# A slot table of a decoder layer rearranged: LN1 in place between the attentions, feed forward pieces around the value slots

## The chip, the core and the metric

One core of a Trainium2 chip runs the whole program in one launch. The metric is device time in microseconds; lower is better. TensorE (PE in the profile), VectorE (DVE), ScalarE (ACT), GpSimd (POOL) and SyncE (SP, which issues DMAs) each run their own instruction stream in order and meet through semaphores.

## What is computed

A pre-layernorm decoder layer on 8 batch elements of 512 tokens by 512 features. Each element is independent.

```python
def _layernorm(x, axis=-1, eps=1e-05):
    m = jnp.mean(x, axis=axis, keepdims=True)
    v = jnp.var(x, axis=axis, keepdims=True)
    return (x - m) / jnp.sqrt(v + eps)
# self attention: 16 heads of 32, q = k = v
p = jnp.einsum('bsd,ed->bse', x, Wv) + bv
scores = jnp.einsum('bhqd,bhkd->bhqk', p, p) / math.sqrt(dk)
out = jnp.einsum('bsd,ed->bse', softmax(scores) @ p, Wo) + bo
# cross attention: no projections; keys and values are halves of memory,
# key bias b, mask by seq_len
logits = einsum(query * dh ** -0.5, k_mem) + b + mask
# feed forward, weights int / 127, hidden 1536
h = silu(gate) * up
x = x + attn(LN(x)); x = x + xattn(memory, LN(x)); x = x + ffn(LN(x))
```

## The kernel before, in words

Tokens lie on partitions in four tiles of 128; the 16 heads form four groups of four. Activations are split in a float16 part and a float16 remainder ("lo"), and stacked along the contraction, so that one matmul has nearly the precision of three. For each attention a group of heads has 16 units, one per pair of head and tile, each a 128 by 512 score tile.

A unit is worked on twice. In a *maxima* step TensorE makes scores with queries on partitions into `score_a` (line 609) and VectorE takes the row maxima, `negmax` (934). In a *probs* step TensorE makes the scores again with keys on partitions into `score_b` (625), now with the maxima as an extra row of the contraction, and ScalarE takes exponentials into `probs` (785). Both buffers have two halves, so TensorE may be two units ahead of VectorE and of ScalarE. The maxima of a group become that row by a small transpose (`shift`, 615), a copy and a DMA. *values* (637, 643) multiplies four units' probabilities with the values; GpSimd then adds probabilities of two tiles, two passes after every second values step (1028), and *denom* (658) sums them on TensorE. In self attention VectorE inverts the denominators (`divide`, 940), GpSimd multiplies (1036), ScalarE makes the float16 part (`fold`, 814), GpSimd the remainder (1040), and `out_proj` (686) follows. In cross attention numbers are transposed back (`back_d`, `back_o`, 666, 674), divided on VectorE (945, 953) and added on GpSimd (1048).

LN1, LN2 and LN3 stand ahead of self attention, cross attention and feed forward: `stats` and aggregates on VectorE (886, 891), `rstd` on GpSimd, `scale` on VectorE (902), four transposes per tile on TensorE (`norm`, 570), a float16 part on ScalarE (750) and `norm_lo` on VectorE (910). LN1's scale reads `xin` and writes `xn`. `proj` (582), `proj_add`, `proj_t` (592) and `proj_lo` (923) make the stacked queries and keys of self attention, and `stack_proj` copies them by DMA (481). The feed forward has two halves of 256 tokens, each 12 `gate_up` pieces in two steps (703), then `down` (720); `silu` is a tanh on ScalarE (825) and two VectorE passes (976, 980), `hidden` a float16 part on ScalarE (830) and a remainder on GpSimd (1054).

All engines walk one list. `layout()` puts every step into a numbered slot; within a slot the kinds UNIT_MAX, UNIT, AFTER, OTHER, FFN follow each other, and each engine does its share of a step where it stands in the list. A batch element has 64 *self slots* (one unit of self attention each), 38 *middle slots* and 64 *cross slots*, 166 in a period. Self slot n of element b is n slots behind the start of its period. Maxima stand ahead of the probabilities by LEAD units (28). The feed forward of element b starts in self slot 19 of element b+1, one piece per slot, and skips slots with a projection or an LN transpose; LN3 of element b stands in self slots 12 to 19 of b+1, and LN1 and the projections of b+1 in the cross slots of b.

Everything that TensorE makes beside scores and values goes into three banks `work`. `Work` deals them out along the list: a claiming step takes the bank that was released longest ago in the list's order, whichever is free first on the chip, and TensorE waits for that release. Banks of `gate_up` are released by VectorE's second SiLU pass, of `proj_t` by `proj_lo`, of `back_d` by `back_r`.

## Time and profile before

| what | value |
|---|---|
| median of 3 runs | 1987.17 us (1986.63 to 1987.86) |
| the profiled execution, its own time | 1985.78 us |
| its span, first to last instruction | 1984.0 us |
| busy: PE, DVE, ACT, POOL | 1756.2, 1251.6, 907.3, 938.5 us |
| mean granted TensorE clock | 0.953 of full speed |

The span is 1.8 us shorter than the execution's own time, which stands 1.4 us under the median. The ends of matmuls are modelled, and consecutive ones overlap, so what one costs is read from the distance of starts. The granted clock has two levels here, 1.00 (2.4 GHz) and 0.50 (1.2 GHz).

### The profile page before, as it was taken

What the parts mean: (1) busy time and instruction counts of PE and PEld (TensorE: products, weight loads), DVE (VectorE), ACT (ScalarE), POOL (GpSimd) and SP (SyncE); (2) the same over time, 40 slices, a digit from 0 to 9 for tenths busy, and PEclk for the clock granted to TensorE, in tenths of its full rate; (3) what the DMA queues carried; (4) which work ended last, traced back from release to release, by engine and by line L of the source; (5) the groups of instructions that cost most, each with busy time, mean ns of one, the idle gap of its engine ahead of it and who ended that gap; (6) DMA issues with size and microseconds to landing.
All of it is one profiled execution on the core that took longest, in us unless ns stands there. A gap on an engine that the chain in (4) does not pass through costs nothing.

```text
span 1984.0 us, 34665 instructions
## 1 busy us (share of the span) xinstructions
PE 1756.2 (89%) x13632; PEld 873.2 (44%) x13632; DVE 1251.6 (63%) x2155; ACT 907.3 (46%) x1807; POOL 938.5 (47%) x714
## 2 busy tenths in 40 slices
PE   3876989999899998999989998999989999899869
PEld 2232326553355424553355533655345542555246
DVE  4746666486666766577664866658665776747433
ACT  1362555435553455524644255533555345542632
POOL 1152456534574256633655246642556426653632
PEclk9786999999999999999989999999989999999979
DMA  4543132112311033110421123110340104111000
GB/s 133 122 131 103 24 89 55 46 27 46 84 48 44 20 51 103 30 45 12 91 76 45 28 33 94 49 45 20 49 105 23 46 18 84 57 40 28 6 1 22
DMA packets 109396, 107.86 MB, mean 54 GB/s; under 512 B 38297, under 2 KB 87833, under 8 KB 108209
## 3 DMA queue, kind: packets, MB, share of 16 engines
q1 hardware_dynamic: 107186, 105.37, 21.8%
q8 instruction: 109, 1.79, 0.4%
q10 hardware_dynamic: 2048, 0.27, 0.1%
q14 instruction: 53, 0.43, 0.1%
HBM read 46.58 MB, written 8.41 MB: 28 GB/s over the span
## 4 chain that ended last, share of the span: by engine, by line
PE 59%; DVE 18%; POOL 10%; issue 4%; ACT 3%; DMA 3%; SPq 2%; POOLq 0%; ACTq 0%; DVEq 0%
PE work L703 10%; PE score_a L609 9%; POOL probs L1028 8%; DVE negmax L934 8%; PE work L720 8%; PE score_b L625 6%; PE attn L643 5%; PE attn L637 5%; PE work L658 5%; PE work L686 4%; PE work L582 4%; DVE bst L886 2%; DVE den L940 2%; DMA q_stack<-pqT 2%; PE work L570 2%
## 5 line engine op out<-in xcount | busy, mean ns | idle before, releaser
L934 DVE TENSOR_REDUCE negmax<-score_a 128x1 f32<-128x512 f32 x1024 | 674.2, 683 | 279.3 <-PE score_a L609 275.0
L1028 POOL TENSOR_TENSOR probs<-probs 128x1024 f32<-128x1024 f32 x256 | 599.3, 2363 | 529.7 <-PE attn L637 303.2
L785 ACT ACTIVATE probs<-score_b 128x512 f32<-128x512 f32 x1024 | 594.1, 597 | 551.7 <-PE score_b L625 545.7
L609 PE MATMUL score_a<-k_stack,q_stack 99*128 99x512 f16 (+1 forms) x1024 | 412.6, 404 | 121.7 <-DVE negmax L934 88.2
L625 PE MATMUL score_b<-q_stack,k_stack 100*128 100x512 f16 (+1 forms) x1024 | 398.8, 391 | 28.2 <-ACT probs L785 25.3
L609 PEld LDWEIGHTS score_a<-k_stack,q_stack 99*128 99x128 f16 (+1 forms) x1024 | 100.6, 98 | 381.8 <-DVE negmax L934 263.7
L1054 POOL TENSOR_TENSOR hid<-hraw,hid 128x256 f16<-128x256 f32 x192 | 135.1, 704 | 281.1 <-ACT hid L830 281.1
L703 PE MATMUL work<-x3T,wg 128*128 128x256 f16 x1536 | 204.0, 277 | 5.5 <-DVE x3T L910 5.5
L703 PE MATMUL work<-x3T,wu 128*128 128x256 f16 x1536 | 205.1, 277 | 0.0
L720 PE MATMUL work<-wd,hid 128*128 128x512 f16 x768 | 180.9, 379 | 0.5 <-DVE hraw L980 0.5
L703 PEld LDWEIGHTS work<-x3T,wu 128*128 128x128 f16 x1536 | 149.1, 99 | 61.8 <-issue 27.0
L703 PEld LDWEIGHTS work<-x3T,wg 128*128 128x128 f16 x1536 | 148.2, 99 | 63.4 <-issue 27.2
L976 DVE SCALAR_TENSOR_TENSOR th<-th,work 128x256 f32<-128x256 f32 x192 | 78.7, 410 | 137.7 <-ACT th L825 137.4
L830 ACT ACTIVATE hid<-hraw 128x256 f16<-128x256 f32 x192 | 79.6, 415 | 153.6 <-DVE hraw L980 153.6
L643 PE MATMUL attn<-probs,v_self 128*32 128x128 f32 x4096 | 149.8, 290 | 0.0
L658 PE MATMUL work<-probs,ones 128*32 128x512 f32 x1024 | 137.5, 609 | 11.5 <-POOL probs L1028 11.5
L625 PEld LDWEIGHTS score_b<-q_stack,k_stack 100*128 100x128 f16 (+1 forms) x1024 | 100.9, 99 | 103.0 <-ACT probs L785 45.7
L643 PEld LDWEIGHTS attn<-probs,v_self 128*32 128x32 f32 x4096 | 116.0, 141 | 53.5 <-issue 41.0
L637 PE MATMUL attn<-probs,v_ctx 128*32 128x512 f32 x1024 | 138.1, 612 | 1.0 <-ACT probs L785 1.0
L940 DVE RECIPROCAL den<-den 128x128 f32<-128x128 f32 x128 | 112.3, 919 | 35.0 <-ACT den L809 35.0
L720 PEld LDWEIGHTS work<-wd,hid 128*128 128x128 f16 x768 | 72.6, 98 | 92.8 <-issue 9.5
L582 PE MATMUL work<-wv,actT 128*128 128x512 f16 x384 | 103.9, 385 | 3.7 <-issue 3.7
(73 smaller groups left out, 1433.9 us busy)
## 6 DMA issues: line engine op xcount, KB each, us to landing
k_stack<-pqT SPq DMA_DIRECT2D x192, 128.0 KB
q_stack<-pqT SPq DMA_DIRECT2D x96, 128.0 KB
xin<-in_x SPq DMA_DIRECT2D x32, 256.0 KB, 5.1
res<-in_x SPq DMA_DIRECT2D x8, 1024.0 KB, 5.2
v_ctx<-in_ctx SPq DMA_DIRECT2D x8, 1024.0 KB, 6.2
keyT<-in_ctx_kT SPq DMA_DIRECT2D x32, 256.0 KB, 3.3
out<-res SPq DMA_DIRECT2D x32, 256.0 KB, 2.0
q_stack<-actT SPq DMA_DIRECT2D x96, 64.0 KB
```

Of the source, the lines that this page charges most:

```text
L582: last = nc.tensor.matmul(bank_of(key), actT[:, a, k, P * t:P * (t + 1)], wv[:, c, k, :], start=k == 0 and n == 0, stop=k == KD - 1 and n ...
L609: nc.tensor.matmul(score_a[:, n % 2, :], q_stack[0:K_MAX[x_], g, j, P * t:P * (t + 1)], k_stack[0:K_MAX[x_], g, j, :], start=True, stop=Tr ...
L625: nc.tensor.matmul(score_b[:, n % 2, :], k_stack[0:rows, g, j, P * kt:P * (kt + 1)], q_stack[0:rows, g, j, :], start=True, stop=True).then ...
L637: last = nc.tensor.matmul(attn[DH * j:DH * (j + 1), :], head_values(x_, kt, g, j), probs[:, kt, j, :], start=kt == 0, stop=kt == T - 1)
L643: last = nc.tensor.matmul(attn[DH * i:DH * (i + 1), P * j:P * (j + 1)], head_values(x_, kt, g, j), probs[:, kt, j, P * i:P * (i + 1)], sta ...
L658: last = nc.tensor.matmul(bank_of(key)[DH * i:DH * (i + 1), :], ones[:], summed, start=half == 0, stop=half == 1)
L703: last = nc.tensor.matmul(bank_of(key)[:, HALF * half:HALF * (half + 1)], wt[:, k, P * m:P * (m + 1)], x3T[:, a, k, :], start=k == 0 and a ...
L720: last = nc.tensor.matmul(bank_of(key), hid[:, a, m, P * tt:P * (tt + 1)], wd[:, m, :], start=m == 0 and a == 0, stop=m == MH - 1 and a == 1)
L785: nc.scalar.activation(probs[:, kt, j, :], score_b[:, n % 2, :], ACT.Exp, scale=(1.0 / (SP_ * SP_ * DH ** 0.5), 1.0 / CA_SCORE)[x_]).then_ ...
L934: nc.vector.tensor_reduce(negmax[:, g % 2, T * j + t:T * j + t + 1], score_a[:, n % 2, :], AX_X, ALU.max, negate=True).then_inc(max_done, 1)
L940: nc.vector.reciprocal(den[:, P * q:P * (q + 1)], den[:, P * q:P * (q + 1)]).then_inc(inverted, 1)
L1028: nc.gpsimd.tensor_tensor(probs[:, kt, j:j + 2], probs[:, kt - 1, j:j + 2], probs[:, kt, j:j + 2], ALU.add).then_inc(sums, 1)
```

## The change

No instruction is added or taken away, and only LN1's scale touches other memory: it now writes over `xin` (`normalized`), so it no longer shares two buffers `xn` with LN2, and the next load of `xin` waits for LN1's transposes. The rest moves steps between slots:

- LEAD of self attention 28 to 22. The maxima of the next element start at cross slot 42 instead of 36 and end at self slot 41 instead of 35. Cross attention's stay where they are.
- In self attention, reciprocals and fold two slots later; the output projection at 33 instead of 31 slots behind a group's start for groups 0 and 1 (four slots), for groups 2 and 3 at 33 and 34 (two slots).
- LN1: statistics in middle slots 2, 4, 6, 8 instead of cross slots 0 and 1, scales in middle slots 11, 14, 17, 20 instead of cross slots 3 to 8, transposes in cross slots 10 to 13. The projections start in cross slot 14 instead of 9, `proj_lo` stands right behind the maxima of its slot, and the first stack is loaded in slot 33 instead of 28.
- LN3: statistics and aggregates in two halves, self slots 13 and 15, instead of 12 and 13.
- Feed forward pieces also skip slots with a values step. The last piece moves from cross slot 1 to 7, the last gate-up step of the first half from self slot 51 to 60.

```diff
--- before.py
+++ after.py
@@ -45,10 +45,12 @@
 
 MID = 38
 PERIOD = 2 * PHASE + MID
-LEAD = 28
+LEAD = {SA: 22, CA: 28}
 Q_LAST_TILE = (1, 2, 3)
 LAG = 2
-NORM2 = 40
+LATE = 4
+OUT_AT = 33
+PROJ_AT = 14
 FIRST_FFN = 19
 
 
@@ -82,10 +84,18 @@
 def max_slot(b, x, i):
 
     if x == SA:
-        return sa_slot(b, i - LEAD)
-    if i >= LEAD:
-        return ca_slot(b, i - LEAD)
-    return mid_slot(b, MID - PHASE // 2 + i)
+        return sa_slot(b, i - LEAD[SA])
+    return ca_slot(b, i - LEAD[CA] - (LATE if i < LEAD[CA] else 0))
+
+
+def out_slot(g, k):
+
+
+    return OUT_AT + (k if g < 2 else k // 2)
+
+
+def norm2_slot(g):
+    return out_slot(g, KD - 1) + 6
 
 
 def ffn_pieces(b):
@@ -134,15 +144,16 @@
                 put(at + 23, AFTER, ("den_copy", b, x, g))
                 if x == SA:
                     for q in range(T):
-                        put(at + 24 + q // 2, OTHER, ("divide", b, g, q))
-                    put(at + 27, OTHER, ("fold", b, g))
+                        put(at + 26 + q // 2, OTHER, ("divide", b, g, q))
+                    put(at + 29, OTHER, ("fold", b, g))
                     for k in range(KD):
-                        put(at + 31 + k, OTHER, ("out_proj", b, g, k))
-                    put(at + 35, OTHER, ("out_add", b, g))
-                    put(at + 36, OTHER, ("stats", 2, b, g), ("rstd", 2, b, (g,)))
-                    put(at + 38, OTHER, ("scale", 2, b, g))
-                    put(at + NORM2, OTHER, ("norm", 2, b, g))
-                    put(at + NORM2 + 1, OTHER, ("norm_lo", 2, b, g))
+                        put(at + out_slot(g, k), OTHER, ("out_proj", b, g, k))
+                    done = at + out_slot(g, KD - 1) + 1
+                    put(done, OTHER, ("out_add", b, g))
+                    put(done + 1, OTHER, ("stats", 2, b, g), ("rstd", 2, b, (g,)))
+                    put(done + 3, OTHER, ("scale", 2, b, g))
+                    put(at + norm2_slot(g), OTHER, ("norm", 2, b, g))
+                    put(at + norm2_slot(g) + 1, OTHER, ("norm_lo", 2, b, g))
                 else:
                     put(at + 25, OTHER, ("back_d", b, g))
                     put(at + 26, OTHER, ("back_r", b, g), ("back_o", b, g))
@@ -150,45 +161,46 @@
 
         if b > 0:
             put(sa_slot(b, 3), OTHER, ("load_v", b))
-            put(sa_slot(b, 11), OTHER, ("load_x", b))
+            put(sa_slot(b, 12), OTHER, ("load_x", b))
             for t in range(T):
                 put(sa_slot(b, (21, 22, 28, 36)[t]), OTHER, ("add_bo", b, t))
         if b + 1 < B:
-            put(sa_slot(b, 30), OTHER, ("load_ordered", b + 1))
+            put(sa_slot(b, 5), OTHER, ("load_ordered", b + 1))
         for g in range(G):
             put(sa_slot(b, 6 + 8 * g), OTHER, ("keys", b, g))
             put(sa_slot(b, UNITS * (g + 1) + 1), AFTER, ("stack_keys", b, g))
 
         for part, tile in enumerate(Q_LAST_TILE):
             for g in range(G):
-                at = sa_slot(b, max(UNITS * tile + NORM2 + 2, UNITS * (g + 1) + 1))
+                at = sa_slot(b, max(UNITS * tile + norm2_slot(tile) + 2, UNITS * (g + 1) + 1))
                 put(at, AFTER, ("queries", b, part, g))
 
         if b + 1 < B:
             for t in range(T):
-                put(ca_slot(b, t // 2), OTHER, ("stats", 1, b + 1, t))
-            put(ca_slot(b, 1), OTHER, ("rstd", 1, b + 1, (0, 1, 2, 3)))
+                put(mid_slot(b, 2 + 2 * t), OTHER, ("stats", 1, b + 1, t))
+            put(mid_slot(b, 9), OTHER, ("rstd", 1, b + 1, (0, 1, 2, 3)))
             for t in range(T):
-                put(ca_slot(b, (3, 4, 7, 8)[t]), OTHER, ("scale", 1, b + 1, t))
-                put(ca_slot(b, (6, 7, 9, 10)[t]), OTHER, ("norm", 1, b + 1, t))
-                put(ca_slot(b, (7, 8, 10, 11)[t]), OTHER, ("norm_lo", 1, b + 1, t))
-                at = ca_slot(b, 9 + KD * t)
+                put(mid_slot(b, 11 + 3 * t), OTHER, ("scale", 1, b + 1, t))
+                put(ca_slot(b, 10 + t), OTHER, ("norm", 1, b + 1, t))
+                put(ca_slot(b, 11 + t), OTHER, ("norm_lo", 1, b + 1, t))
+                at = ca_slot(b, PROJ_AT + KD * t)
                 for k in range(KD):
                     put(at + k, OTHER, ("proj", b + 1, t, k))
                 put(at + KD, OTHER, ("proj_add", b + 1, t))
                 put(at + KD + 1, OTHER, ("proj_t", b + 1, t))
-                put(at + KD + 2, OTHER, ("proj_lo", b + 1, t))
+                put(at + KD + 2, UNIT, ("proj_lo", b + 1, t))
             for g in range(G):
-                put(max(ca_slot(b, 28), ca_slot(b, UNITS * (g + 1) + 1)), AFTER, ("stack_proj", b + 1, g))
-
-        at = ca_slot(b, UNITS * 3 + 28)
-        for t in range(T):
-            put(at + t // 2, OTHER, ("stats", 3, b, t))
-        put(at + 1, OTHER, ("rstd", 3, b, (0, 1, 2, 3)))
+                at = max(PROJ_AT + KD * T + 3, UNITS * (g + 1) + 1)
+                put(ca_slot(b, at), AFTER, ("stack_proj", b + 1, g))
+
+        at = ca_slot(b, UNITS * 3 + 29)
+        for half in (0, 1):
+            put(at + 2 * half, OTHER, ("stats", 3, b, 2 * half), ("stats", 3, b, 2 * half + 1),
+                ("rstd", 3, b, (2 * half, 2 * half + 1)))
         for t in (0, 1):
-            put(at + 3 + t, OTHER, ("scale", 3, b, t))
-            put(at + 5 + t, OTHER, ("norm", 3, b, t))
-            put(at + 6 + t, OTHER, ("norm_lo", 3, b, t))
+            put(at + 2 + t, OTHER, ("scale", 3, b, t))
+            put(at + 4 + t, OTHER, ("norm", 3, b, t))
+            put(at + 5 + t, OTHER, ("norm_lo", 3, b, t))
 
     for c in range(MH):
         put(sa_slot(0, 3 + 7 * c), OTHER, ("weights", c))
@@ -197,7 +209,7 @@
     for b in range(B):
         slot = sa_slot(b + 1, FIRST_FFN)
         for piece in ffn_pieces(b):
-            while any(s[0] in ("out_proj", "proj", "norm") for s in slots.get(slot, ([],) * 5)[OTHER]):
+            while any(s[0] in ("out_proj", "proj", "norm", "values") for kind in slots.get(slot, ()) for s in kind):
                 slot += 1
             for later, step in piece:
                 put(slot + later, FFN if later == 0 else OTHER, step)
@@ -435,7 +447,13 @@
 
         def rstd_count(ln, b, tile):
 
-            return 3 * (T * b + tile + 1) if ln == 2 else 2 * (b + 1)
+            if ln == 2:
+                return 3 * (T * b + tile + 1)
+            return 2 * (2 * b + tile // 2 + 1) if ln == 3 else 2 * (b + 1)
+
+        def normalized(ln, t):
+
+            return xin[:, t, :] if ln == 1 else xn[:, t % 2 + 2 * (ln == 3), :]
 
         def head_values(x_, kt, g, j):
 
@@ -493,7 +511,7 @@
                     sp.dma_start(res1[:], x[b].rearrange("(t p) d -> p t d", p=P)).then_inc(x_in, 16)
                 elif kind == "load_ordered":
                     b = step[1]
-                    sp.wait_ge(normed[1], T * b)
+                    sp.wait_ge(norm_t[1], T * b)
                     load_ordered(b)
                 elif kind == "load_v":
                     b = step[1]
@@ -568,7 +586,7 @@
                     bank = bank_of(step)
                     for k in range(KD):
                         last = nc.tensor.transpose(bank[:, P * k:P * (k + 1)],
-                                                   xn[:, t % 2 + 2 * (ln == 3), P * k:P * (k + 1)], ident[:])
+                                                   normalized(ln, t)[:, P * k:P * (k + 1)], ident[:])
                     last.then_inc(norm_t[ln], 1)
                 elif kind == "proj":
                     _, b, t, k = step
@@ -892,9 +910,9 @@
                 elif kind == "scale":
                     _, ln, b, t = step
                     dve.wait_ge(rstd[ln], rstd_count(ln, b, t))
-                    if t >= 2:
+                    if ln != 1 and t >= 2:
                         dve.wait_ge(norm_t[ln], T * b + t - 1)
-                    src, dst = (xin, res1, res2)[ln - 1][:, t, :], xn[:, t % 2 + 2 * (ln == 3), :]
+                    src, dst = (xin, res1, res2)[ln - 1][:, t, :], normalized(ln, t)
                     if ln == 2:
 
                         src = src.rearrange("p (g j d) -> p g j d", g=G, j=HG)
```

**ScalarE at the end of element 3's self slots**, around the fold of group 2 (line 814, in the changed file 832): before,

```order
L809 ACTIVATE den<-work 128x512
L785 ACTIVATE probs<-score_b 128x512
L750 ACTIVATE actT<-work 128x4x128
L785 ACTIVATE probs<-score_b 128x512 x3
L814 ACTIVATE actT<-attn_div 128x4x4x32
L785 ACTIVATE probs<-score_b 128x512 x4
L800 ACTIVATE attn_raw<-attn 128x512
L825 ACTIVATE th<-work 128x256
```

and with the change:

```order
L848 ACTIVATE hid<-hraw 128x256
L803 ACTIVATE probs<-score_b 128x512 x3
L832 ACTIVATE actT<-attn_div 128x4x4x32
L843 ACTIVATE th<-work 128x256
L803 ACTIVATE probs<-score_b 128x512
L848 ACTIVATE hid<-hraw 128x256
L768 ACTIVATE x3T<-work 128x4x128 x2
L803 ACTIVATE probs<-score_b 128x512
L818 ACTIVATE attn_raw<-attn 128x512
```

The tanh (`th`) of the last gate-up piece and the two LN3 copies (`x3T`) now stand right behind the fold; before, only exponentials did.

**VectorE at LN3 of element 2**, from the maxima of self slot 12 on: before,

```order
L934 TENSOR_REDUCE negmax<-score_a 128x1
L886 BN_STATS bst<-res 128x6 x2
L934 TENSOR_REDUCE negmax<-score_a 128x1
L886 BN_STATS bst<-res 128x6 x2
L891 BN_AGGR mv<-bst 128x2 x4
L934 TENSOR_REDUCE negmax<-score_a 128x1
L967 SCALAR_TENSOR_TENSOR pqT<-keyT,pqT 128x512
L934 TENSOR_REDUCE negmax<-score_a 128x1
L902 TENSOR_SCALAR xn<-res,mv,rs 128x512
```

and with the change:

```order
L952 TENSOR_REDUCE negmax<-score_a 128x1 x2
L904 BN_STATS bst<-res 128x6 x2
L909 BN_AGGR mv<-bst 128x2 x2
L952 TENSOR_REDUCE negmax<-score_a 128x1
L985 SCALAR_TENSOR_TENSOR pqT<-keyT,pqT 128x512
L952 TENSOR_REDUCE negmax<-score_a 128x1
L904 BN_STATS bst<-res 128x6 x2
L909 BN_AGGR mv<-bst 128x2 x2
L920 TENSOR_SCALAR xn<-res,mv,rs 128x512
L952 TENSOR_REDUCE negmax<-score_a 128x1
```

One maxima pass moved ahead of the first statistics, and the second statistics moved behind the keys and one more.

**TensorE at the first transposed queries of element 4** (`v_self` read, line 592, now 610): before,

```order
L625 MATMUL score_b<-q_stack,k_stack 128x512
L592 MATMUL work<-ident,v_self 128x128 x4
L582 MATMUL work<-wv,actT 128x512 x3
L609 MATMUL score_a<-k_stack,q_stack 128x512
L625 MATMUL score_b<-q_stack,k_stack 128x512
L582 MATMUL work<-wv,actT 128x512 x3
L609 MATMUL score_a<-k_stack,q_stack 128x512
L625 MATMUL score_b<-q_stack,k_stack 128x512
```

and with the change:

```order
L643 MATMUL score_b<-q_stack,k_stack 128x512
L676 MATMUL work<-probs,ones 32x512 x4
L610 MATMUL work<-ident,v_self 128x128 x4
L600 MATMUL work<-wv,actT 128x512 x3
L627 MATMUL score_a<-k_stack,q_stack 128x512
L643 MATMUL score_b<-q_stack,k_stack 128x512
L633 MATMUL work<-ident,negmax 16x128
L600 MATMUL work<-wv,actT 128x512 x3
L627 MATMUL score_a<-k_stack,q_stack 128x512
L643 MATMUL score_b<-q_stack,k_stack 128x512
```

The small transpose of the maxima (`negmax`) now stands one projection step and one unit behind it.

## Rows read from the trace of the kernel before

**Rows 1.** Stretches, fourth period: length; busy PE, PEld, DVE, ACT, POOL; clock, DMA, GB/s

```profile
761.70:768.50 6.80, 5.11 (x41) 2.71 (x42) 4.74 (x12) 1.86 (x4) 2.28 (x3) 0.50 0.64 212
768.60:826.70 58.10, 54.81 (x579) 33.93 (x577) 36.63 (x62) 32.62 (x71) 40.49 (x32) 1.00 0.17 43
864.09:870.90 6.81, 5.87 (x25) 3.74 (x26) 4.95 (x10) 2.01 (x5) 4.39 (x5) 0.50 0.23 51
sum 233.97, PE 215.12 PEld 108.83 DVE 155.59 ACT 110.44 POOL 117.22; mean PE 30.73 PEld 15.55 DVE 22.23 ACT 15.78 POOL 16.75
```

**Rows 2.** The waits of TensorE in that period: us in total, times, longest

```profile
PE score_a L609 <- DVE negmax L934: 10.0, 10, 3.3
PE score_b L625 <- ACT probs L785: 1.5, 1, 1.5
```

**Rows 3.** Timeline of PE at LN3: start, us, engine, line, operation, [idle before <-releaser]

```profile
761.04 0.39 PE L609 MATMUL score_a<-k_stack,q_stack 96*128 96x512 f16 x1 [3.33 <-DVE negmax L934]
763.22 0.61 PE L609 MATMUL score_a<-k_stack,q_stack 96*128 96x512 f16 x1 [1.57 <-DVE negmax L934]
```

**Rows 4.** Timeline of DVE at the same place

```profile
759.11 1.29 DVE L886 BATCH_NORM_STATS2 bst<-res 128x6 f32<-128x512 f32 x2 [2.45 <-POOL res L1048]
```

**Rows 5.** Sums, fold and hidden remainders: timelines of POOL and ACT, page part 5

```profile
837.65 4.65 POOL L1028 TENSOR_TENSOR probs<-probs 128x1024 f32<-128x1024 f32 x2 [6.40 <-PE attn L643]
843.55 0.63 ACT L814 ACTIVATE actT<-attn_div 128x512 f16<-128x512 f32 x1 [2.25 <-POOL attn_div L1036]
L1054 POOL TENSOR_TENSOR hid<-hraw,hid 128x256 f16<-128x256 f32 x192 | 135.1, 704 | 281.1 <-ACT hid L830 281.1
```

**Rows 6.** Timeline of PE at the last gate-up of a half

```profile
828.18 0.66 PE L570 MATMUL work<-ident,xn 128*128 128x128 f32 x4 [1.49 <-DVE hraw L980]
828.98 1.11 PE L643 MATMUL attn<-probs,v_self 128*32 128x128 f32 x32
```

**Rows 7.** Timelines of PE and DVE in the middle slots, at group 3's reciprocals

```profile
858.26 0.60 PE L570 MATMUL work<-ident,xn 128*128 128x128 f32 x4
858.70 0.38 PE L609 MATMUL score_a<-k_stack,q_stack 99*128 99x512 f16 x1
858.92 1.04 PE L703 MATMUL work<-x3T,wg 128*128 128x256 f16 x8
859.79 0.38 PE L609 MATMUL score_a<-k_stack,q_stack 99*128 99x512 f16 x1
862.21 0.39 PE L609 MATMUL score_a<-k_stack,q_stack 99*128 99x512 f16 x1 [1.17 <-DVE negmax L934]
865.03 0.61 PE L609 MATMUL score_a<-k_stack,q_stack 99*128 99x512 f16 x1 [1.55 <-DVE negmax L934]
865.43 1.92 PE L703 MATMUL work<-x3T,wu 128*128 128x256 f16 x8
859.07 1.75 DVE L940 RECIPROCAL den<-den 128x128 f32<-128x128 f32 x2
```

**Rows 8.** LN1 in the cross slots: timelines of PE, DVE and POOL, source view of L902

```profile
902.96 0.38 PE L609 MATMUL score_a<-k_stack,q_stack 99*128 99x512 f16 x1 [0.72 <-DVE negmax L934]
912.46 0.63 PE L570 MATMUL work<-ident,xn 128*128 128x128 f32 x4 [0.61 <-DVE xn L902]
909.94 2.38 DVE L902 TENSOR_SCALAR xn<-xin,mv,rs 128x512 f32<-128x512 f32 x1
909.69 4.84 POOL L1028 TENSOR_TENSOR probs<-probs 128x1024 f32<-128x1024 f32 x2 [6.08 <-PE attn L637]
L902 DVE TENSOR_SCALAR xn<-xin,mv,rs x32: 534/539/2380, 12.0 to 1610.7; 128x512 f32<-128x512 f32 x32
```

**Rows 9.** Transposed queries of tile 0: timelines of PE and DVE

```profile
917.78 0.60 PE L592 MATMUL work<-ident,v_self 128*128 128x128 f32 x4
919.89 0.68 DVE L923 SCALAR_TENSOR_TENSOR pqT<-work,pqT 128x512 f16<-128x512 f32 x1
```

**Rows 10.** Timeline of PE at the next element's first maxima

```profile
948.49 0.39 PE L609 MATMUL score_a<-k_stack,q_stack 96*128 96x512 f16 x1 [1.68 <-DMA q_stack<-pqT]
```

## The prediction

> **What bounds the kernel now.** I read the fourth period of the program (742 to 976 us, its slots of batch element 3), since periods 1 to 7 repeat each other. Stretch sums first: TensorE is busy 215.1 of 234.0 us, VectorE 155.6, GpSimd 117.2, ScalarE 110.4 [rows 1]. The edit adds no work to TensorE, so what it can win is the 18.9 us per period in which TensorE waits, and what those waits cost in clock. Two stretches ran at 0.50 of the full clock, that is at the lower of its two levels (1.2 of 2.4 GHz): one behind the waits of 3.33 and 1.57 us at LN3, one behind those of 1.17 and 1.55 us at the reciprocals of group 3. The 58 us between them hold waits of 0.91 and 1.49 us and stayed at 1.00 [rows 1, 3, 7]. The waits view says who ends the idle: VectorE's maxima in ten of the waits, 10.0 us, and ScalarE's exponentials in one of 1.5 us [rows 2]. A maxima pass of TensorE may run two ahead of VectorE, an exponential likewise, so every wait below is a queue of VectorE, ScalarE or GpSimd that has fallen two units behind.
>
> **The sum, place by place, per period.** Each price is the new wait minus the old one; new waits come from walking the new queue order with the old durations. A TensorE step starts the next one 0.22 us later for maxima or scores, 0.66 for a transposed tile with its maxima, 0.87 for half a gate-up piece [rows 7], 1.1 for values [rows 6].
>
> LN3 statistics. VectorE's statistics wait until 759.11 for GpSimd's residual, and the maxima pass queued behind them holds TensorE 3.33, then 1.57 us [rows 3, 4]. One slot later, one more maxima pass gets ahead. From 759.11 on VectorE then does 1.3 us of statistics, two small aggregates and a maxima pass, which reads as many elements as a statistics pass and is put at the same 0.6: TensorE resumes near 761.3 after a wait of 3.1 us, and waits 0.7 for the next. That is 1.1 us less, and I add 0.8 for LN3's scales and remainders, which no longer stand behind four statistics: gain 1.9, between 0 (the wait only moves) and 4.9.
>
> Reciprocals two slots later (groups 0 to 2). One pair takes 1.75 us [rows 7]. In group 0, self slots 26 to 28 give VectorE some 6 us of work beside 3.9 of TensorE: a wait of 1.0 again, not 0.9. In group 1 ScalarE's fold blocks the exponentials as before, since it waits for two GpSimd sums and the product either way: 1.7 instead of 1.5 [rows 2]. Together +0.4 (-1.5 to +1.5).
>
> The bank behind the fold of group 2. This is the term that decides. Before, the second LN3 transpose waits 1.49 us for the bank of the last gate-up [rows 6]; nothing waits at the fold of group 2, because only down pieces stand there. Now the last SiLU of the half stands in self slot 61 right behind that fold in ScalarE's queue, and the first down piece of self slot 63 takes this very bank. The fold starts 5.9 us after GpSimd's sums start [rows 5]; a hidden remainder that now precedes the product adds 0.7, and the fold itself takes 0.6 [rows 5]; tanh and two VectorE passes I put at 1.2, since together they held TensorE 1.49 us behind a single transpose [rows 6]. The bank is free 8.4 us after the values of self slot 57. TensorE is there after a transpose (0.7), two gate-up halves (2.2), values (1.3), two transposes (1.1) and a score pass: 5.5. New wait 2.9, less 1.49: +1.4. Its ends: -1.5 if the bank is free in time, +2.5 if more GpSimd work gets in front.
>
> LN1 in the middle slots. Statistics and scales, 0.6 and 0.54 us each [rows 4, 8], some 4.8 us in all, land where VectorE already has a maxima pass per slot, half a SiLU and the 3.5 us of reciprocals. Around those, waits of about 1.25 and 1.65 replace 1.17 and 1.55 [rows 7]; in middle slots 17 to 25, with two scales and a statistics pass, I get three waits of 0.5 to 0.9 more where there is 0.6 now. +1.2 (0 to +4).
>
> LN1 out of cross slots 0 to 10. The waits of 0.72 and 0.61 us go [rows 8]; down pieces fill these slots instead, and VectorE is light there. -1.3 (0 to -2).
>
> The projections. The transposed queries of tile 0 went from TensorE (917.78) to VectorE's remainder (end 920.57) in 2.8 us [rows 9]. Now group 2's small transpose of the maxima takes that bank 1.5 us behind (cross slots 19 and 20, nothing but a projection step and one unit between): wait 1.3. The last projection takes the bank of the reciprocal column in its own slot: 0.4. +1.7 (0 to +2.5).
>
> The stack. TensorE waits 1.68 us for the stacked queries of the next element [rows 10]. The load starts five slots later, is needed six later, behind two denominators: wait gone. But cross slots 36 to 41 lose their maxima, so denominator step 1 comes 3.7 us behind the values, where the sums before it take 4.65 [rows 5]: wait 1.0 or a little more. -0.5 (-1.7 to +0.5).
>
> These make +1.0 us per period, +7.0 over seven. Clock: an unbroken wait of 2.9 us in a dense stretch is more than the 1.17 and 1.55 that were followed by 6.8 us at half clock, in which a gate-up half took 1.92 instead of 1.04 us [rows 1, 7]. I take 3.4 us at half clock, a loss of 1.7, seven times: +11.9 (ends 0 and 24). Edges: element 0 has six lone maxima passes less ahead of its first score, 0.6 each, and denser slots later, -3.5; the halved LN3 statistics save 1.3 once in the tail. -4.8 (0 to -8). Sum: 1985.8 + 7.0 + 11.9 - 4.8 = 1999.9 for an execution like the profiled one, which stood 1.4 us under the median: **2001 us**.
>
> A rule that speaks against the change: scales beside GpSimd. All 32 LN1 scales take 534 to 539 ns but the longest 2380, and in this period that one (909.94) stood beside GpSimd's sums, which run from 909.69 [rows 8]. In the middle slots the scales meet GpSimd's product, fold and hidden passes instead. The Trainium skill (GPSIMD Engine Reference, section 1, Specifications) says that VectorE and GpSimd share their SBUF interfaces, with contention when a VectorE instruction runs in a 2-port mode; by that rule these scales and not the maxima would be held. The trace agrees; what it would cost here is rival C, worked out from rows.
>
> **Rivals.** A: the bank of group 2 is free in time. For it: today's fold leaves TensorE just unblocked, and waits elsewhere let queues catch up. Against it: the 5.9 us of the chain stand in the rows. It decides if TensorE needs over 8.4 us from values to claim, where I count 5.5. Then 2.9 + 1.7 us go, seven times: 2001 - 32 = 1969; with the middle's 1.2 gone too, 1961. This is the faster side.
> B: the wait comes but the clock holds: 2001 - 12 = 1989, no change that can be told (0.2%, about 4 us, is what a measurement of this kernel can tell). For it: the wait may fall so that neither part of it suffices, as the 1.49 us did not.
> C: the scales are held. Four of them, each by a GpSimd pass of 0.7 us [rows 5], in a stretch where VectorE decides: 2.8 us in seven periods, 2001 + 20 = 2021. For it the 2380 ns; against it, that a scale which starts first is not held.
>
> **Chances.** Forecast (new wait, lower clock behind it; 1991 to 2014) 0.42, A 0.32, B 0.16, C 0.10. Faster 0.32, same 0.16, slower 0.52. The forecast is the likeliest, so its time stands. Range: A reaches down to 1961, C up to 2021; leaving out the tail of each gives 1963 to 2017. The forecast's own range is 1991 to 2014.
>
> **What would show it.** In the new profile, TensorE waits 2 to 3.5 us on the first down piece for VectorE's product of the last gate-up, seven times, with half clock behind. LN3's first wait stays near 3 us, the second falls under 1. The small transpose waits about 1.3 us for the remainder of the queries. The stack's wait is gone, and denominators wait about 1 us for GpSimd. No wait on maxima in cross slots 3 to 10; three small ones in middle slots 17 to 25. I am wrong if the down piece does not wait, if the clock holds behind it, or if the LN3 waits vanish.

## The result, and the profile after

The changed kernel took 1972.47 us (median of 4 runs, 1971.31 to 1976.02) where the kernel before took 1987.51 (4 runs, 1986.63 to 1990.09): a ratio of 0.9925, interval [0.9908, 0.9942]. It is faster by 15 us (0.75%), where 2001 us, 14 us slower, was forecast. The waits went nearly where the prediction put them. The time at half clock did not.

The page's head and its busy times, after (the profiled execution took 1972.14 us):

```profile
span 1970.3 us, 34665 instructions
PE 1748.3 (89%) x13632; PEld 873.5 (44%) x13632; DVE 1237.5 (63%) x2155; ACT 906.1 (46%) x1807; POOL 948.8 (48%) x730
```

GpSimd (POOL) executes 730 instructions here and 714 before: the second half of LN3's statistics brings two small GpSimd passes per batch element more, under 1 us together, so the change does add work, if little.

The waits view of TensorE, after, some of its rows (who ended the wait; us in total, times, longest):

```profile
PE score_a L627 <- DVE negmax L952: 77.8, 102, 3.1
PE work L738 <- DVE hraw L998: 22.0, 8, 3.1
PE work L676 <- POOL probs L1046: 17.0, 25, 4.0
PE work L633 <- DVE pqT L941: 8.6, 7, 1.2
PE work L610 <- DVE v_self L935: 6.2, 8, 0.8
```

The second of these rows is the term that the prediction called decisive, the first down piece behind the fold of group 2. This is its chain in the fourth period (batch element 3), in the timelines of PE, ACT, POOL and DVE (start, us, engine, line, operation, idle before and who ended it). Line numbers of the kernel after are 18 higher than before in this part.

```profile
828.26 0.38 PE L643 MATMUL score_b<-q_stack,k_stack 97*128 97x512 f16 x1
831.72 2.55 PE L738 MATMUL work<-wd,hid 128*128 128x512 f16 x11 [3.07 <-DVE hraw L998]
```

```profile
829.85 0.63 ACT L832 ACTIVATE actT<-attn_div 128x512 f16<-128x512 f32 x1 [3.02 <-POOL attn_div L1054]
830.38 0.36 ACT L843 ACTIVATE th<-work 128x256 f32<-128x256 f32 x1
```

```profile
823.27 4.70 POOL L1046 TENSOR_TENSOR probs<-probs 128x1024 f32<-128x1024 f32 x2
827.93 0.67 POOL L1072 TENSOR_TENSOR hid<-hraw,hid 128x256 f16<-128x256 f32 x1
828.56 1.26 POOL L1054 TENSOR_TENSOR attn_div<-attn_raw,den 128x512 f32<-128x512 f32 x1
```

```profile
831.24 0.42 DVE L998 SCALAR_TENSOR_TENSOR hraw<-th,work 128x256 f32<-128x256 f32 x1
```

In order of time: GpSimd's two sums, a hidden remainder and the product come first; ScalarE's fold waits 3.02 us for the product; the tanh of the last SiLU stands behind the fold; VectorE's product releases the bank, and TensorE, which had waited since 828.65, starts. Forecast was a wait of 2.9 us, and 3.07 came. It takes the place of the 1.49 us of [rows 6].

LN3, the middle slots and the new waits of the projections, after, in the timeline of PE; they answer to [rows 3], [rows 7], [rows 9] and [rows 10]:

```profile
755.79 0.61 PE L627 MATMUL score_a<-k_stack,q_stack 96*128 96x512 f16 x1 [3.07 <-DVE negmax L952]
756.99 0.61 PE L627 MATMUL score_a<-k_stack,q_stack 96*128 96x512 f16 x1 [0.16 <-DVE negmax L952]
...
853.80 0.39 PE L627 MATMUL score_a<-k_stack,q_stack 99*128 99x512 f16 x1 [1.01 <-DVE negmax L952]
856.52 0.38 PE L627 MATMUL score_a<-k_stack,q_stack 99*128 99x512 f16 x1 [1.46 <-DVE negmax L952]
...
916.98 0.28 PE L633 MATMUL work<-ident,negmax 128*16 128x128 f32 x1 [1.23 <-DVE pqT L941]
936.03 0.63 PE L610 MATMUL work<-ident,v_self 128*128 128x128 f32 x4 [0.82 <-DVE v_self L935]
943.37 1.06 PE L676 MATMUL work<-probs,ones 128*32 128x512 f32 x8 [0.87 <-POOL probs L1046]
```

Now the clock, in the windows view of the same stretches (length; busy PE, PEld, DVE, ACT, POOL; clock, DMA, GB/s):

```profile
755.33:762.16 6.83, 6.20 (x45) 3.51 (x46) 5.88 (x13) 2.06 (x4) 4.33 (x5) 0.50 0.77 242
762.16:850.00 87.84, 81.74 (x826) 46.98 (x825) 54.00 (x92) 43.51 (x91) 54.17 (x45) 1.00 0.13 34
850.00:870.00 20.00, 16.68 (x121) 11.19 (x119) 19.77 (x40) 3.76 (x10) 7.72 (x11) 1.00 0.13 34
```

The second window holds the new wait of 3.07 us, and the clock stayed at 1.00. So it did behind the middle pair of waits, where [rows 1] shows 6.81 us at 0.50. This is the surprise: an unbroken wait of 3 us was let pass in this period, though not in all, and the old stretch behind the middle pair was gone.

**Two sums per kernel.** For what follows I add, of each trace, TensorE's waits of over 0.15 us per period, which is W (the timeline of PE, mean of the periods of batch elements 1 to 6), and the time at clock 0.50 in the periods of elements 1 to 7, which is H. Before: W 17.72, H 78.5. After: W 18.38, H 51.2. While the clock is at half, about half of that time is lost, so 7 W + H/2 should account for a kernel. It does so to some 14 us: over all 17 programs of this study, whose spans differ by 91 us, the span less 7 W less H/2 stays between 1809 and 1823 us. That is good enough for the large differences, not for one of a few us. From before to after: waits +4.6 us, clock -13.7 us, edges -3.8 us (start of element 0's self slots 70.9 to 67.2, its period 203.9 to 205.7, what follows element 7's last score pass 91.8 to 90.0). Sum -12.9; the spans differ by 13.7.

**How far one trace goes.** W and H are read from one execution of each program, and the granted clock differs between executions of one program. The mean clock of the four executions of the kernel after is 0.960, 0.959, 0.959 and 0.956; in 39 executions of the kernel before it lies between 0.949 and 0.958, with a mean of 0.953. Twice the part that is missing to 1, times the span, is the time at half clock in the whole execution (0.953 and 1984.0 us give 186 us; the trace has 184.6). So the time at half clock of one program moves by some 16 us in four executions and by 36 us in 39. The large waits repeat (LN3's first, the middle pair, the first down piece: to 0.02 us), small ones do not, and the difference in W between before and after, 0.66, is as large as that between traces of the kernel before with another start: W is 17.7, 18.0 and 18.4 in before, e13 and e14, and 18.4, 18.4 and 18.5 in after, e8 and e15. So the +4.6 us of waits is good to some 4 us.

### The profile page after: what moved, and what is told of

It reads as the page before. It is cut to its first block, busy times and chain, and to the rows that moved or that the text cites. A ratio compares the mean times of both kernels' runs of the same rounds, so it can differ in the third digit from the quotient of the medians.

```text
span 1970.3 us, 34665 instructions
## 1 busy us (share of the span) xinstructions
PE 1748.3 (89%) x13632; PEld 873.5 (44%) x13632; DVE 1237.5 (63%) x2155; ACT 906.1 (46%) x1807; POOL 948.8 (48%) x730
## 4 chain that ended last, share of the span: by engine, by line
PE 58%; DVE 21%; POOL 10%; ACT 4%; issue 4%; DMA 2%; SPq 1%; DVEq 0%; POOLq 0%; ACTq 0%
PE score_a L627 9%; PE work L738 9%; DVE negmax L952 8%; POOL probs L1046 8%; PE score_b L643 7%; PE work L721 6%; PE attn L655 6%; PE attn L661 5%; PE work L704 5%; PE work L676 5%; PE work L600 5%; DVE den L958 4%; DVE hraw L998 2%; DVE th L994 2%; PE work L588 1%
## 5 line engine op out<-in xcount | busy, mean ns | idle before, releaser
L952 DVE TENSOR_REDUCE negmax<-score_a 128x1 f32<-128x512 f32 x1024 | 682.3, 685 | 381.1 <-PE score_a L627 375.2
L738 PE MATMUL work<-wd,hid 128*128 128x512 f16 x768 | 188.7, 391 | 22.0 <-DVE hraw L998 22.0
L721 PE MATMUL work<-x3T,wu 128*128 128x256 f16 x1536 | 200.3, 273 | 0.0
```

The lines of the kernel that those rows point to most:

```text
L721: last = nc.tensor.matmul(bank_of(key)[:, HALF * half:HALF * (half + 1)], wt[:, k, P * m:P * (m + 1)], x3T[:, a, k, :], start=k == 0 and a ...
L738: last = nc.tensor.matmul(bank_of(key), hid[:, a, m, P * tt:P * (tt + 1)], wd[:, m, :], start=m == 0 and a == 0, stop=m == MH - 1 and a == 1)
L952: nc.vector.tensor_reduce(negmax[:, g % 2, T * j + t:T * j + t + 1], score_a[:, n % 2, :], AX_X, ALU.max, negate=True).then_inc(max_done, 1)
```

## The experiments

Medians and intervals are against the kernel before on the same chip (medians of 1986.0 to 1989.2 us there).

**e1, the wait behind the fold.** The kernel after, with the fold of group 2 one slot later, so that the last SiLU's tanh stands ahead of it:

```diff
-                    put(at + 29, OTHER, ("fold", b, g))
+                    put(at + (30 if g == 2 else 29), OTHER, ("fold", b, g))
```

> The changed kernel, with the fold of group 2 one slot later, so that ScalarE does the last tanh of the first half ahead of it. Theory 1 (waits add up, and the bank wait of 3.07 us is one of them): the wait of the down piece for its bank goes in all seven periods, and the half clock behind it where there is one: 7 x 3.07 = 21 us and about 4 us of clock, 1972 - 25 = 1947, between 1944 and 1953. Theory 2 (the engine that is late stays late, so the wait reappears at the next step that needs ScalarE or GpSimd, the values or the output projection): 1965 to 1972, with a new wait of 2 us or more between middle slots 0 and 6.

Measured: 1947.12 us, ratio 0.9798 [0.9784, 0.9813], W 16.3, H 37.5. In the timelines of ACT and PE the fold still waits for GpSimd, but TensorE waits little behind it any longer:

```profile
822.73 0.63 ACT L832 ACTIVATE actT<-attn_div 128x512 f16<-128x512 f32 x1 [1.67 <-POOL attn_div L1054]
```

```profile
821.77 2.76 PE L738 MATMUL work<-wd,hid 128*128 128x512 f16 x12 [0.26 <-DVE hraw L998]
825.17 1.11 PE L661 MATMUL attn<-probs,v_self 128*32 128x128 f32 x32 [0.64 <-ACT probs L803]
```

The 3.07 us became 0.26 and 0.64. The prediction's mechanism for this wait is right; moving one operation by one slot is worth 25 us.

**e2, LN1's statistics and scales back in cross slots 0 to 8.** The kernel after, except:

```diff
-                put(mid_slot(b, 2 + 2 * t), OTHER, ("stats", 1, b + 1, t))
-            put(mid_slot(b, 9), OTHER, ("rstd", 1, b + 1, (0, 1, 2, 3)))
+                put(ca_slot(b, t // 2), OTHER, ("stats", 1, b + 1, t))
+            put(ca_slot(b, 1), OTHER, ("rstd", 1, b + 1, (0, 1, 2, 3)))
-                put(mid_slot(b, 11 + 3 * t), OTHER, ("scale", 1, b + 1, t))
+                put(ca_slot(b, (3, 4, 7, 8)[t]), OTHER, ("scale", 1, b + 1, t))
```

> The changed kernel, with LN1's statistics and scales back in cross slots 0 to 8, where the down pieces now stand. Theory 1 (LN1 costs VectorE the same wherever it stands; only a dense stretch of TensorE hides it, and cross slots 0 to 8 are dense now): the waits of middle slots 17 to 25 (1.4 us in all) go and nothing comes in the cross slots: 5 to 10 us faster than the changed kernel, 1962 to 1967. Theory 2 (the move of LN1 is what won): the waits of 1.9 us per period of the kernel before come back, 13 us, 1985. Between the two, if the scale beside GpSimd's sums (2.38 us before) comes back: about 1972.

Measured: 1957.14 us, 0.9853 [0.9836, 0.987], W 16.6, H 51.2. The middle waits fell to 0.53 and 1.04 us, and nothing came back in the cross slots, where down pieces now give TensorE work beside VectorE's statistics. Moving LN1's statistics and scales costs the change 15 us, more than theory 1 expected. The scale of 2.38 us did not come back either, as the source view of L920 shows:

```profile
L920 DVE TENSOR_SCALAR xin<-xin,mv,rs x32: 536/539/547, 12.0 to 1582.4; 128x512 f32<-128x512 f32 x32
```

**e3, feed-forward pieces back in the slots with values.**

```diff
-            while any(s[0] in ("out_proj", "proj", "norm", "values") for kind in slots.get(slot, ()) for s in kind):
+            while any(s[0] in ("out_proj", "proj", "norm") for s in slots.get(slot, ([],) * 5)[OTHER]):
```

> The changed kernel, with feed forward pieces in the slots with a values step again. Theory 1 (sum of waits): the bank wait of 3.07 us goes, since the last gate-up no longer stands behind a fold, and some 1.5 us of other bank waits return: 1961 to 1972. Theory 2 (the even spread of the pieces is what won, by keeping TensorE dense and its clock up): 1980 to 1990, with more stretches at half clock than the 11 of the changed kernel.

Measured: 1955.87 us, 0.9845 [0.983, 0.9859], W 14.8, H 71.7. The bank wait of 3.07 us is gone, since the last SiLU of the half no longer stands behind that fold; a wait of 2.24 us in middle slot 14 and more half clock are the price. As it stands in the change, leaving out the slots with values costs 17 us.

**e4, LN3's two halves alone, in the kernel before.** The diff is the part of the change on LN3 and nothing else.

> The kernel before, with LN3's statistics in two halves one slot later, and nothing else. Theory 1: the waits at LN3 shrink from 5.7 to 3.7 us in seven periods: 14 us, and the half clock behind them gets shorter in some: 1987.5 - 14 to 18 = 1969 to 1974; this part alone would be the whole gain of the change. Theory 2 (VectorE is late there anyway and the wait moves into the following slots): 1984 to 1988.

Measured: 1973.77 us, 0.9935 [0.9919, 0.9951], W 16.4, H 71.7. The two waits of [rows 3] became 3.16 and 0.45 us. This part alone gives 12 of the 15 us; the rest of the change nets to some 3 us.

**e5, e1 and e2 together**, to see whether the prices add up.

> Both single repairs in one kernel: the fold of group 2 one slot later, and LN1's statistics and scales back in the cross slots. Theory 1 (each wait is a place of its own, the prices add up): 1972.5 - 25.4 - 15.3 = 1932 us (1927 to 1937); the waits of 3.07 us (first down piece) and of 1.01 us (middle slot 13) are both gone or under 0.6, and the sum of TensorE's waits per period is near 14.5 us. Theory 2 (the two draw on the same slack of VectorE and ScalarE around the middle slots, the gain of one holds part of the other): 1940 to 1947, with a wait of 1 us or more somewhere in middle slots 0 to 16 that neither single repair had.

Measured: 1937.39 us, 0.9748 [0.9734, 0.9763], W 14.4, H 40.9. The waits add up to 0.1 us (14.5 expected). The time is 5 us over: H is 40.9 us, where e1 has 37.5 in spite of the larger waits. The new wait that theory 2 needed isn't there.

**e6, the reciprocals two slots later, alone**, in the kernel before:

```diff
-                        put(at + 24 + q // 2, OTHER, ("divide", b, g, q))
-                    put(at + 27, OTHER, ("fold", b, g))
+                        put(at + 26 + q // 2, OTHER, ("divide", b, g, q))
+                    put(at + 29, OTHER, ("fold", b, g))
...
-                        put(at + 31 + k, OTHER, ("out_proj", b, g, k))
+                        put(at + 33 + k, OTHER, ("out_proj", b, g, k))
```

(out_add, LN2's steps and the queries' loads follow two slots later too.)

> The kernel before with only the reciprocals, folds, output projections and LN2 two slots later. The prediction's term was +0.4 us per period, so 1989 us (beside 1986 of the kernel before on this chip). Theory 1, as the kernel after shows it (1.49 us on ScalarE's exponentials became 0.94, the two waits in the middle slots 1.17 and 1.55 became 1.01 and 1.46): -0.7 us per period, 1981 us (1977 to 1985), and the half-clock stretches behind the waits of the middle slots are still there. Theory 2 (this part alone takes away the half clock in the middle slots, four stretches of 6.8 us): 1981 - 14 = 1967 us (1964 to 1973).

Measured: 2002.45 us, 1.0075 [1.006, 1.009]: slower, which neither theory had. W is only 18.1, but H 122.9. The middle slots in the timeline of PE, and the windows view of the stretch behind them:

```profile
865.12 0.39 PE L609 MATMUL score_a<-k_stack,q_stack 99*128 99x512 f16 x1 [1.25 <-DVE negmax L934]
868.88 0.61 PE L609 MATMUL score_a<-k_stack,q_stack 99*128 99x512 f16 x1 [2.49 <-DMA q_stack<-actT]
...
890.72 0.39 PE L609 MATMUL score_a<-k_stack,q_stack 99*128 99x512 f16 x1 [1.96 <-DMA q_stack<-actT]
```

```profile
867.50:874.50 7.00, 5.62 (x24) 3.55 (x25) 4.54 (x9) 2.12 (x5) 4.30 (x5) 0.51 0.24 52
```

The cross attention's queries of tiles 2 and 3 come late over DMA. Half clock follows each of the two places in all seven periods, 6.8 us behind the first and 3.4 behind the second.

**e12, the same with its companions.** Besides e6's edit: output projections of groups 2 and 3 two to a slot, self maxima led by 22 units, `LATE` as in the change, and LN1's scale in place, but in its old slots. Parts of the edit, beside the kernel before:

```diff
-LEAD = 28
+LEAD = {SA: 22, CA: 28}
+LATE = 4
+    return OUT_AT + (k if g < 2 else k // 2)
```

> Of the change only the reciprocals, folds and output projections two slots later, with the output projections of groups 2 and 3 two to a slot, the self maxima led by 22 units and the cross maxima begun four slots earlier (LN1 in place, but at its old slots); LN3, LN1's slots, projections and feed-forward slots as before. Beside e6 (2002.5 us), which has the two slots alone. Theory 1 (the pairs and the earlier maxima are what keeps the queries of tiles 2 and 3 from being late, the two DMA waits of 2.48 and 2.14 us per period in e6): both waits are gone, 1972.5 - 16.6 (feed forward) - 15.3 (LN1) + 13.7 (LN3) = 1954 us, less up to 12 for the projections: 1942 to 1956. Theory 2 (the wait for those queries is only taken over by VectorE's maxima): 1975 us or more, and over 2 us of waits in middle slots 13 to 15.

Measured: 1973.56 us, 0.9922 [0.9907, 0.9938], W 16.5, H 88.7. Both DMA waits are gone, as theory 1 says, and the time is 29 us under e6: the companions pay for the two slots twice over. The time is 18 us over theory 1's upper end. Most of that is in the waits that e10 shows.

**e7, the residual between the sums.** LN3's statistics wait for GpSimd's last residual, which stands behind two sums of the next element's values [rows 4]. As e5, and GpSimd does the second of those sums after the residual:

```diff
-                    for j in (0, 2):
+                    for j in (0,) if b > 0 and (x_, g, kt) == (SA, 0, 1) else (0, 2):
...
+                    if g == G - 1 and b + 1 < B:
+                        nc.gpsimd.tensor_tensor(probs[:, 1, 2:4], probs[:, 0, 2:4],
+                                                probs[:, 1, 2:4], ALU.add).then_inc(sums, 1)
```

> As e5, and GpSimd adds the last residual of the cross attention before the second of the two sums of the next element's first values, no longer behind both (2.33 us each). Theory 1: VectorE's LN3 statistics start when that residual is done, which is when the product is there (0.7 us after the first sum ends): 1.6 us earlier. TensorE's wait of 3.05 us in self slot 16 falls to about 1.5, 7 x 1.6 = 11 us; if its half-clock stretch (3.4 us, costs 1.7) goes with it, 12 us more: e5 less 11 to less 23 us. Theory 2: the wait only moves, since VectorE's scales or remainders of LN3 and the sum that is now late are next: e5 less 0 to less 4 us, with a new wait of over 1 us in self slots 17 to 24.

Measured: 1921.88 us, 0.967 [0.9654, 0.9686], W 13.3, H 20.5. The timeline of POOL shows the residual ahead of the second sum:

```profile
732.81 2.35 POOL L1046 TENSOR_TENSOR probs<-probs 128x1024 f32<-128x1024 f32 x1 [4.03 <-PE attn L661]
735.89 1.29 POOL L1066 TENSOR_TENSOR res<-res,attn_div 128x512 f32<-128x512 f32 x1 [0.73 <-DVE attn_div L971]
737.14 2.35 POOL L1070 TENSOR_TENSOR probs<-probs 128x1024 f32<-128x1024 f32 x1
```

LN3's waits of 3.06 and 0.41 us became 1.52 and 0.72. Half clock stands behind them in four of seven periods, no longer in all. 15.5 us less than e5.

**e9, the projections one slot earlier.** As e7, with `PROJ_AT = 13` for 14.

> As e7, with LN1's value projections of the next element begun one cross slot earlier (13, not 14). Theory 1: the small transpose of the maxima in cross slot 20 finds its bank, whose remainder on VectorE is now one slot ahead: the wait of 1.23 us goes, and half of it comes back at the third projection, which then stands right behind the release of its bank (0.3 to 0.7 us). -0.7 us per period, e7 less 5 us (less 10 to 0): 1917 us. Theory 2 (the wait only moves, since all three banks stay in use in cross slots 19 to 26): e7 to within 2 us, with waits of 1.2 us together in cross slots 20 to 23.

Measured: 1909.60 us, 0.9607 [0.959, 0.9624], W 11.6, H 13.7. This is the fastest version found. The small transpose no longer waits for VectorE's queries (the row L633 <- DVE pqT is absent), and neither does the last transpose of the values. The expectation had half of the first come back and did not have the second. The waits view of PE:

```profile
PE score_a L627 <- DVE negmax L952: 56.7, 88, 1.8
PE work L676 <- POOL probs L1046: 17.4, 26, 4.0
PE work L738 <- DVE hraw L998: 2.3, 8, 0.5
```

**e10, feed-forward pieces in the slots with values, on top of e7**, with the fold of group 2 where the change puts it.

> As e7, but feed-forward pieces are back in the slots with values, and the fold of group 2 where the change puts it. Asks whether leaving the slots with values out is worth anything once its bank wait is repaired. By the prices so far: e3 (1955.9) less 15.3 (LN1 back, e2) less 15.6 (residual, e7 against e5) = 1925 us, that is e7 + 3 (1918 to 1932): worth little. If the dense slots cost VectorE more than that (e3's wait of 2.24 us in middle slot 14 stays over 1.8 us and brings half clock in every period): 1933 us or more.

Measured: 1963.38 us, 0.9873 [0.9858, 0.9887], W 15.6, H 81.9. That is 38 us over the sum of single prices, the study's largest miss. The timeline of PE in cross slots 2 to 4, and the windows view behind them:

```profile
886.25 0.39 PE L627 MATMUL score_a<-k_stack,q_stack 99*128 99x512 f16 x1 [1.18 <-DVE negmax L952]
886.48 0.38 PE L643 MATMUL score_b<-q_stack,k_stack 100*128 100x512 f16 x1
888.53 0.59 PE L627 MATMUL score_a<-k_stack,q_stack 99*128 99x512 f16 x1 [1.67 <-DVE negmax L952]
```

```profile
887.03:893.85 6.82, 5.32 (x17) 1.22 (x18) 4.80 (x12) 2.18 (x5) 1.22 (x2) 0.50 0.00 1
```

There are no down pieces between these maxima any more: TensorE has two matmuls of 0.4 us per slot, and LN1's statistics and maxima keep VectorE longer than that. The pair of waits in six periods (2.8 us each, 17 us) and half of the 41 us at half clock behind it make 37 of the 38 us. So in these runs LN1 in the cross slots is cheap only with feed-forward pieces beside it, which is what leaving out the slots with values brings; the change does that and moves LN1 away as well, and pays twice. e12 has the same waits of 1.18 and 1.66 us in six periods, 17 us, with 27 us at half clock behind them: more than its excess.

**e11, the projections back at cross slot 9 on top of e10**, with the stack's load at 28.

> As e10, and the projections back at cross slot 9, LN1's transposes at 6 to 10, the stack's load at 28 (without e10's filling of the slots with values there is no bank for this). The prediction's two terms: projections +1.7 us and stack -0.5 us per period for the change, as measured in the kernel after +2.3 (1.23, 0.29 and 0.82) and -0.5. Theory 1: undone, -1.8 us per period, e10 less 13 us (less 8 to less 18), TensorE waits again 1.8 us for the stack's load and no longer 0.86 for GpSimd's sums. Theory 2 (the earlier projections meet the small transpose at the same place, and the bank waits come back in another slot): e10 to within 4 us, with the 1.8 us of the load on top of 1 us or more in cross slots 20 to 22.

Measured: 1938.70 us, 0.975 [0.9735, 0.9764], W 14.5, H 41.0: e10 less 25 us. The 2.34 us of cross slots 20, 26 and 31 went, 0.8 us came back at LN1's transposes and in cross slot 30, and H fell by 41 us, so a later place for the projections is dear in this setting. But the wait for the stack's load did not return, and GpSimd's 0.86 us stayed. The later load is not what removed the one and brought the other: e11 and e12 load as early as the kernel before. Of e12's parts, the shorter lead of the self maxima is the one that touches these slots; that it is the cause is argued, not shown.

**e8, the kernel after, begun later.** Ahead of the last projection of element 0:

```diff
+                    if (b, t, k) == (0, 3, 0):
+                        for _again in range(8):
+                            nc.tensor.matmul(bank_of(key), actT[:, 0, 0, P * t:P * (t + 1)], wv[:, 0, 0, :],
+                                             start=True, stop=True)
```

> The kernel after, with eight needless matmuls ahead of the last projection of element 0 (3.4 us at the clock of that stretch; their result is overwritten), nothing else changed. Asks whether the half clock behind a wait hangs on the wait alone. If it hangs on where the wait falls in the run as a whole: the same waits to 0.1 us each, but the half-clock stretches stand behind other waits and in other periods than in the kernel after (there: behind self slot 63 in five of seven periods), and the time is 1976 us plus or minus 1.7 us for each stretch more or less (1966 to 1986). If the kind of wait alone decides, the same stretches in the same periods and 1975 to 1977 us.

Measured: 1974.95 us, 0.9937 [0.9922, 0.9951]; element 0's self slots start 2.2 us later. W is 18.40 beside 18.38, and H 68.3 beside 51.2. In the windows view, the period that kept its clock behind the new wait lost it here:

```profile
752.90:759.72 6.82, 6.24 (x45) 3.54 (x46) 5.87 (x13) 2.10 (x4) 4.33 (x5) 0.50 0.83 245
827.99:834.82 6.83, 5.59 (x20) 1.96 (x24) 2.73 (x5) 2.64 (x7) 1.82 (x2) 0.50 0.45 120
```

So the same waits in the same order bring half clock in other periods. That the later start did it is not shown: the four executions of e8 have mean clocks of 0.958, 0.958, 0.962 and 0.961, which is on average no more half clock than in the four of the kernel after (159 us beside 164 in the whole execution).

**e13, e14, e15, the kernel before with 8 and with 16 such matmuls, the kernel after with 16.** The clock is where the prediction failed, so is the change's clock gain a property of its waits, or of one start or one execution?

> The kernel before with the eight needless matmuls of e8. Asks whether the half clock that the change took away is a property of its waits. Theory 1 (the size of the waits in one place counts, the start only shifts which periods show it): the pair of waits in middle slots 11 and 12 (1.17 and 1.55 us) is again followed by half clock in three to six of seven periods, half-clock time in periods 1 to 7 is 70 to 90 us (78.5 in the kernel before), and the time is 1986 to 1994 us. Theory 2 (chance of the start): half-clock time may fall to 50 to 65 us, and the time to 1975 to 1983 us, by the start alone.

> The kernel before with sixteen needless matmuls. Theory 1: half-clock time 70 to 90 us and 1988 to 1996 us, half clock behind the pair in the middle slots in three periods or more. Theory 2: like e13, anything from 50 to 90 us, and not the same as e13.

> The kernel after with sixteen needless matmuls. Theory 1: no half clock behind the middle pair (1.01 and 1.46 us) in six of seven periods or all, half-clock time 45 to 70 us (51.2 in the kernel after, 68.3 in e8), 1974 to 1983 us. Theory 2: half clock behind the middle pair in three periods or more, and 80 us or more of it in all, 1985 us or more.

Measured: 1987.46 us (0.9996 [0.9982, 1.001]), 1987.87 (0.9996 [0.9985, 1.0007]) and 1978.60 (0.9943 [0.9925, 0.9961]). H over the three starts:

| | H, us | periods with half clock behind the middle pair | behind the first down piece |
|---|---|---|---|
| before, e13, e14 | 78.5, 75.1, 68.3 | 4, 4, 2 of 7 | no wait there |
| after, e8, e15 | 51.2, 68.3, 61.4 | 0, 0, 0 of 6 | 4, 5, 3 of 7 |

(The last period has no next element, and its middle waits are 0.53 and 1.04 us in the kernel after; so six periods have the pair.)

Theory 1 holds in the main: the middle pair of 1.17 and 1.55 us brings half clock in some periods of each trace, the pair of 1.01 and 1.46 us in none of 18. Other traces agree: e4, which keeps the old pair, has half clock behind it in five of seven periods, and e1, which has the new pair without the wait of 3.07 us ahead of it, in one of six. The theory's numbers were too narrow (in e14 two periods, not three, 68.3 us, not 70, and 1987.87 us, not 1988), and e14 lies within theory 2's numbers too. The mean H of the three traces differs by 13.7 us, 7 us of time, where the first comparison had 13.7 us of time. The clocks of all executions say nearly the same: by them the kernel before, e13 and e14 spend 186, 182 and 173 us at half clock in a whole execution (39, 9 and 9 executions), the kernel after, e8 and e15 164, 159 and 165 (4 each), which is 18 us less, or 9 us of time. So there is a clock gain, of some 7 to 9 us; the rest of the 13.7 us is peculiar to the two executions that were compared first. The median times fell by 15.0, 12.5 and 9.3 us at the three pairs of starts.

## Why the prediction was wrong

**The step that failed is the clock.** It read: "I take 3.4 us at half clock, a loss of 1.7, seven times: +11.9", and it left every old stretch in place. The runs show three faults in it. The old stretches did not stay: behind the middle pair 20.5 us of H went, behind the wait for the stack 3.4 us, and behind LN3 they shortened from 54.6 to 34.1 us. These waits had become a little smaller; that this is why is likely (at LN3, e4 shortens the waits alone and has 41.0 us behind them), but not shown for each place. The new stretches came in four of seven periods, 17.1 us in all, 8.5 us of time instead of 11.9. And the same wait brings half clock in one period and not in the next, and in other periods in another trace (e8), so the count could not be read from the wait's length. Clock: -13.7 us in the traced executions, some -9 us over all of them, forecast +11.9; both lie outside the ends of 0 and 24, which allowed no gain. This one term is 26 of the 28 us by which the forecast missed.

**The waits, per period, forecast and measured (new less old):** LN3 -1.9, measured -1.5. Reciprocals +0.4, measured -0.5, and a wait of 0.66 us for maxima at the small transpose in self slot 42 that was not foreseen. The bank behind the fold of group 2 +1.4, measured +1.6. LN1 into the middle +1.2, measured +0.5: the pair fell where a rise was forecast, and 20.5 us of half clock went with it. LN1 out of the cross slots -1.3, measured -1.9, since the small transpose's 0.6 us went as well. Projections +1.7, measured +2.3: the 1.23 and 0.29 us as forecast, and 0.82 us for the transposed values on top. The stack -0.5, measured -0.5; the load's 1.82 us gone, 0.86 and 0.47 in its place. Sum +1.0, measured +0.7. Edges -4.8, measured -3.8.

**The rivals.** A (no wait at the fold) has nearly the right time, 1969, for the wrong reason: the wait came at 3.07 us. The stated range, 1963 to 2017, holds the measured 1972 only through A, so that is luck. B (the wait comes, the clock holds) names what happened in three of seven periods but keeps the old stretches, hence its 1989. C (scales held by GpSimd) rests on a misreading of [rows 8]: 534, 539 and 2380 ns are the shortest, the median and the longest of 32 scales, and the trace of the kernel before has seven of 2376 to 2380 ns, one in each of seven periods, each begun 0.26 us after GpSimd's sums. The other 25, with no GpSimd pass beside them, take 534 to 546. TensorE's wait of 0.61 us at LN1's transposes [rows 8] ends with that scale. So holding by GpSimd was part of the kernel before, in every period, and the change took it away. It is not the writing in place that did: e12 has that too, in the old slots, and keeps the long scale (source view of L920 there), while e2, also in place, has GpSimd idle beside its scales and no long one.

```profile
L920 DVE TENSOR_SCALAR xin<-xin,mv,rs x4: 535/542/2378, 895.2 to 903.3; 128x512 f32<-128x512 f32 x4
```

In the middle slots of the kernel after, the scales do meet GpSimd's passes, and take 446 to 965 ns (element 0 has one of 1321):

```profile
L920 DVE TENSOR_SCALAR xin<-xin,mv,rs x4: 448/658/965, 855.3 to 866.6; 128x512 f32<-128x512 f32 x4
```

The longest is 0.4 us over the old median, and two of the four are shorter than it, far from 0.7 us each: C's mechanism is seen and is small there. Where the 0.5 us of the middle comes from was not separated further.

**What the change is made of.** LN3's halves alone: -12 us (e4). The reciprocals alone cost 15 us (e6), with their companions they give 15 (e12). Leaving out the slots with values and moving LN1 each take back 15 to 17 us as they stand (e3, e2), and the single prices do not add where both touch the same slots (e10).

## What to carry to other kernels

A walk through the queues with measured durations gave each wait that it named to within 1 us per period, and their sum to 0.3 us, with one wait of 0.66 us overlooked; the clock is a term of its own, and its old stretches must be priced as movable, with an end that allows a gain. One trace shows one draw of it: compare the mean clocks of several executions before a clock gain is given to a change. Of a minimum, a median and a maximum, the maximum may stand for many: count before it is called the exception. When one engine's operation waits for another's, look at what stands behind it in its queue: one slot for a fold, or one sum behind a residual instead of ahead of it, was worth 25 and 16 us, each as much as the whole change or more. In these runs statistics were cheap only in slots where TensorE had other work (e2, e10), so the two halves of such a move are to be tried together.
